# Own buffers and banks for the last batch's second layer, later wait for the first weights, and new places in the engine orders

## What was changed

A class `SecondLayer` holds the buffers of `second`; there are two, and batch 15 (`end=True`) uses the second one. Its scores, probabilities and their transposes lie in `E_first`, `E_work` and `EE`, the tiles of the inverse. Batch 15 also gets banks of its own (mostly those of the inverse) and own loads of context and mask, while batches 13 and 14 now use the banks and the waits of the loop. `x_T` of the first batch takes the wait for the first weights that stood ahead of TensorE's whole program. One scale matmul runs over 128 rows instead of 16, on a cleared tile. Nearly every number in the position tables is new; those of the head and of the last part that matter are shown.

```diff
+        second_layer = [SecondLayer("", sb("S1", HEADS, P), sb("P1", HEADS, P), sb("P1_T", HEADS, P)),
+                        SecondLayer("_end", E_first, E_work, EE)]
...
-                    second(c, h, at_last["second2"], True)
+                    second(c, h, at_last["second2"], True, True)
...
-        def scores1_bank(g):
-            return [*pre_bank, bank[1], bank[2]][g]
+        def second_bank(end):
+            return bank[0] if end else bank[1]
+        def scores1_bank(g, end):
+            return [core_bank[0], core_bank[1], bank[0], pre_bank[1]][g] if end else [*pre_bank, bank[1], bank[2]][g]
-        def P_T_bank(g, last):
-            return scores1_bank(g) if last else bank[1 + g % 2]
+        def P_T_bank(g, end):
+            return scores1_bank(g, end) if end else bank[1 + g % 2]
-        def up1_bank(i, last):
-            return [*pre_bank, bank[2]][i] if last else bank[2 - i % 2]
-        def down1_bank(i, last):
-            return [bank[1], *pre_bank][i] if last else bank[1 + i % 2]
+        def up1_bank(i, end):
+            return [core_bank[0], core_bank[1], pre_bank[0]][i] if end else bank[2 - i % 2]
+        def down1_bank(i, end):
+            return [bank[0], core_bank[0], core_bank[1]][i] if end else bank[1 + i % 2]
...
         HEAD_PE_AT = {
-                "before.x_T": (24,), "before.qkv": (29,), "before.scores": (48,), "before.A_T": (56, 57, 62, 68,),
-                "before.gram": (108, 162, 165, 169, 196, 230,), "before.colsum_T": (196,), "before.scale": (230,),
-                "warm.pulse": (3, 4, 14, 15, 17, 18, 36, 42, 43, 44, 45, 53, 85, 86, 101, 106, 217, 219, 220, 233, 235, 237, 238, 239,),
+                "before.x_T": (53,), "before.qkv": (75,), "before.scores": (80,), "before.A_T": (112, 121, 182, 232,),
+                "before.gram": (232, 233, 234, 235, 236, 237,), "before.colsum_T": (233,), "before.scale": (235,),
+                "warm.pulse": (10, 36, 43, 49, 50, 51, 52, 53, 55, 83, 107, 109, 110, 111, 121, 139, 163, 176, 178, 179, 210, 211, 212, 213,),
...
         LAST_PE_AT: second1
-                "second.xn_T": (184,), "second.logits": (188,), "second.up": (188, 189, 192,),
-                "second.down": (193, 194, 196,),
+                "second.xn_T": (192,), "second.logits": (193,), "second.up": (195, 196, 199,),
+                "second.down": (206, 207, 208,),
         LAST_PE_AT: finish1
-                ... "finish.hidden_T": (183, 190, 191,), "finish.down": (194,),
+                ... "finish.hidden_T": (192, 193, 195,), "finish.down": (200,),
...
         LAST_DVE_AT: second1
-                "second.weigh": (225, 226,), "second.sum": (227,), "second.x4": (228,),
+                "second.weigh": (223, 224,), "second.sum": (225,), "second.x4": (238,),
         LAST_DVE_AT: finish1
-                "finish.x2": (227,),
+                "finish.x2": (217,),
         LAST_DVE_AT: second2
-                "second.norm_stats": (228,), "second.norm": (229,), "second.q_v": (229,),
-                "second.copy": (229, 230, 231, 232,),
+                "second.norm_stats": (220,), "second.norm": (221,), "second.q_v": (224,),
+                "second.copy": (225, 226, 229, 230,),
...
         @block.tensor
-            pe.wait_ge(first_loaded, 16)
...
-            def transpose_x(p):
+            def transpose_x(p, first):
+                if first:
+                    pe.wait_ge(first_loaded, 16)
                 pe.wait_ge(pre_xn_ready, p + 1)
...
-                mm(pre_bank[1][:, P:P + HEADS], field("ones")[0:HEADS, :], scale_diag[0:HEADS, :],
-                   start=True, stop=True).then_inc(scale_ready, 1)
+                mm(pre_bank[1][:, P:P + HEADS], field("ones"), scale_diag[:], start=True, stop=True).then_inc(scale_ready, 1)
...
             def warm(h, at, last):
-                    if not last and at["warm.pulse"].index(h) == 0:
-                        pe.wait_ge(spreads_cleared, 1)
+                    if at["warm.pulse"].index(h) == 0:
+                        if last:
+                            pe.wait_ge(E_copied, STEPS * GROUPS * B)
+                        else:
+                            pe.wait_ge(spreads_cleared, 1)
```

More of the change, by code:

```diff
@@ L62, in both @@
         def both(name, *shape):
-            return [sb(f"{name}_{layer}", *shape) for layer in (0, 1)]
+            return [sb(f"{name}_{layer}", *shape) for layer in (0, 1, 2)]
         core_bank = [ctx.enter_context(nc.psum_tensor(f"core_bank{i}", [P, BANK], F32)) for i in range(CORE_BANKS)]
@@ L324, in build @@
         PE_AT = {
[L325 to L329, removed]
@@ L330, in build @@
-            "finish.down": (79,), "second.x_T": (3,), "second.qkv": (5,), "second.scores": (9,),
-            "second.P_T": (41, 46, 47, 48,), "second.P_v": (50,), "second.out": (51,), "second.xn_T": (60,),
-            "second.logits": (65,), "second.up": (66, 70, 71,), "second.down": (74, 76, 77,),
+            "core.Av_turned": (5,), "before.x_T": (15,), "before.qkv": (17,), "before.scores": (23,),
+            "before.A_T": (46, 48, 52, 59,), "before.colsum_T": (65,), "before.scale": (68,),
@@ new lines, in build @@
+            "before.gram": (71, 72, 73, 74, 77, 79,), "finish.u_E": (2, 5, 14, 18,), "finish.u_turned": (4, 10, 17,),
+            "finish.out": (21,), "finish.xn_T": (26,), "finish.logits": (31,), "finish.up_gate": (39, 52,),
+            "finish.up_linear": (45, 57,), "finish.up_shared": (63,), "finish.hidden_T": (70, 73, 74,),
+            "finish.down": (78,), "second.x_T": (4,), "second.qkv": (5,), "second.scores": (8,),
+            "second.P_T": (36, 39, 42, 45,), "second.P_v": (48,), "second.out": (49,), "second.xn_T": (61,),
@@ L333, in build @@
+            "second.logits": (68,), "second.up": (69, 70, 71,), "second.down": (74, 77, 78,),
         }
         ACT_AT = {
[L335 to L338, removed]
@@ L339, in build @@
-            "second.P_T": (41, 43, 44, 47,), "second.P_v": (47,), "second.xn_T": (57,), "second.gate_exp": (67,),
-            "second.relu": (67, 68, 69,),
+            "core.AvT": (5,), "core.Av_kept": (53,), "before.x_T": (13,), "before.q_k": (17,),
+            "before.exp": (28, 33, 39, 43,), "before.A_T": (46, 52, 57, 60,), "finish.u_E": (1, 7, 14,),
+            "finish.xn_T": (26,), "finish.gate_exp": (37,), "finish.tanh": (39, 52, 62,),
+            "finish.hidden_T": (70, 74, 75,), "second.x_T": (3,), "second.k": (5,), "second.exp": (11, 17, 18, 24,),
@@ L351, in build @@
[L351 to L352 removed]
+            "before.norm_stats": (4,), "before.norm": (9,), "before.v": (14,), "before.max": (22, 29, 30, 31,),
+            "before.inverse_sum": (34, 37, 41, 50,), "before.colsum": (57, 59, 60, 62,), "before.colmax": (64,),
+            "before.scale": (67,), "before.E_first": (68, 69, 71, 75, 78, 79,), "finish.u_turned": (0, 8, 13,),
@@ new lines, in build @@
+            "finish.X": (17,), "finish.x1": (17,), "finish.norm": (22,), "finish.logits": (31,),
+            "finish.swish": (41, 52, 64,), "finish.linear": (42, 55,), "finish.linear_shared": (64,),
+            "finish.gate_groups": (41,), "finish.gate_experts": (42,), "finish.x2": (78,), "second.norm_stats": (0,),
+            "second.norm": (0,), "second.q_v": (1,), "second.copy": (7, 8, 11, 12,), "second.max": (8, 11, 14, 15,),
+            "second.inverse_sum": (15, 18, 31, 35,), "second.x3": (50,), "second.norm3": (57,),
@@ L358, in build @@
-            "before.root": (36,),
+            "second.root_bo": (35,), "second.mask_k": (39,), "before.mask_k": (39,),
+            "second.normalise": (43, 64, 67, 68,), "before.normalise": (65, 68, 69, 71,), "finish.x_bo": (24,),
+            "finish.root": (63,), "finish.combine": (77, 79,), "second.root3": (77,), "second.fill": (35,),
+            "before.root": (39,),
         }
@@ L390, in build @@
             "second0": {
-                "second.x_T": (3,), "second.qkv": (6,), "second.scores": (9,), "second.P_T": (31, 36, 47, 49,),
-                "second.P_v": (51,), "second.out": (55,), "second.xn_T": (60,), "second.logits": (61,),
-                "second.up": (61, 62, 63,), "second.down": (82, 85, 94,),
+                "second.x_T": (2,), "second.qkv": (5,), "second.scores": (9,), "second.P_T": (37, 44, 49, 52,),
+                "second.P_v": (55,), "second.out": (56,), "second.xn_T": (62,), "second.logits": (63,),
@@ L394, in build @@
+                "second.up": (63, 67, 69,), "second.down": (97, 100, 114,),
             },
             "finish0": {
[L396 to L399, removed]
+                "finish.u_E": (1, 6, 15, 22,), "finish.u_turned": (2, 12, 16,), "finish.out": (29,),
@@ L400, in build @@
+                "finish.xn_T": (36,), "finish.logits": (39,), "finish.up_gate": (40, 51,),
+                "finish.up_linear": (44, 56,), "finish.up_shared": (62,), "finish.hidden_T": (87, 97, 101,),
+                "finish.down": (108,),
             },
             "second1": {
```

(111 more changed lines are left out.)

342 lines of the change are left out of this document (173 added, 169 removed).

## The computation

```python
# layer 0, per batch and head
V = scale * K.T                                   # K = softmax(q k^T), 128x128
for _ in range(6):
    KV = K @ V
    V = 0.25 * V @ (13*I - KV @ (15*I - KV @ (7*I - KV)))
x1 = x  + (kernel_1 @ V @ (kernel_3 @ v)) @ Wo + bo
x2 = x1 + moe16(layernorm(x1))
# layer 1
x3 = x2 + softmax(where(mask, q k^T / sqrt(8), -1e9)) @ v @ Wo.T + bo
x4 = x3 + moe8(layernorm(x3)) + shared(...)
```

## Where the time went without the edit

| | value |
|---|---|
| median of three runs | 1129.47 us |
| profiled execution: own time / span | 1130.38 us / 1128.6 us |
| TensorE matmul busy | 1095.8 us (97%) |
| VectorE / ScalarE / GpSimd busy | 828.5 (73%) / 714.4 (63%) / 289.2 us (26%) |
| chain that ended last, TensorE's share | 92% |
| granted TensorE clock, mean | 0.989 |

### Profiler output for the unedited kernel

How to read it: one execution, slowest core, us unless ns; L and a number is a source line. 1 busy time by engine, 2 the same in 40 slices (tenths; PEclk the granted TensorE clock), 3 DMA queues, 4 the chain that set the end, 5 groups by cost and what they waited for, 6 DMA issues and landing times.

```text
span 1128.6 us, 30010 instructions
## 1 busy us (share of the span) xinstructions
PE 1095.8 (97%) x10824; PEld 998.6 (88%) x10824; DVE 828.5 (73%) x2448; ACT 714.4 (63%) x2194; POOL 289.2 (26%) x394
## 2 busy tenths in 40 slices
PE   6999999999999999999999999999999999999786
PEld 5898989899898989989898998989899898998666
DVE  2566677777787877778777787878778787876565
ACT  3666585674848567484866749486574948656423
POOL 2101221231323123132312313131231313222231
PEclk8999999999999999999999999999999999999998
DMA  4000000000000000000000000000000000000000
GB/s 154 8 2 11 1 11 2 15 1 5 8 2 10 0 12 0 5 8 2 10 0 12 0 5 8 2 10 0 12 0 5 8 2 5 0 9 1 6 4 3
DMA packets 14154, 10.14 MB, mean 9 GB/s; under 512 B 3616, under 2 KB 13856, under 8 KB 13984
## 3 DMA queue, kind: packets, MB, share of 16 engines
q1 hardware_dynamic: 14112, 9.57, 2.7%
HBM read 8.52 MB, written 1.05 MB: 8 GB/s over the span
## 4 chain that ended last, share of the span: by engine, by line
PE 92%; DVE 4%; ACT 2%; POOL 1%; issue 0%; DMA 0%; POOLq 0%; SPq 0%; DVEq 0%; ACTq 0%
PE core_bank L585 26%; PE core_bank L583 25%; PE layer_bank L595 7%; PE pre_bank L658 5%; PE layer_bank L726 3%; PE layer_bank L835 3%; PE layer_bank L738 3%; PE layer_bank L822 2%; PE pre_bank L633 2%; PE layer_bank L744 2%; PE layer_bank L805 2%; PE pre_bank L794 1%; PE layer_bank L622 1%; PE layer_bank L719 1%; ACT P L906 1%; ACT A L906 1%
## 5 line engine op out<-in xcount | busy, mean ns | idle before, releaser
L585 PEld LDWEIGHTS core_bank<-F,EE 128*128 128x128 f32 x2560 | 314.3, 191 | 50.7 <-issue 40.6
L585 PE MATMUL core_bank<-F,EE 128*128 128x128 f32 x2560 | 343.5, 277 | 0.6 <-DVE F L1022 0.6
L583 PE MATMUL core_bank<-E_work 128*128 128x128 f32 x2048 | 265.6, 276 | 0.0
L583 PEld LDWEIGHTS core_bank<-E_work 128*128 128x128 f32 x2048 | 246.9, 192 | 10.9 <-issue 10.8
L896 ACT ACTIVATE EE<-core_bank 128x512 f32<-128x512 f32 x320 | 190.8, 608 | 86.4 <-PE core_bank L583 85.2
L1022 DVE SCALAR_TENSOR_TENSOR F<-E_work,core_bank 128x512 f32<-128x512 f32 x256 | 170.9, 682 | 66.9 <-ACT EE L896 62.8
L900 ACT ACTIVATE E_work<-core_bank 128x512 f32<-128x512 f32 x256 | 150.2, 615 | 66.3 <-PE core_bank L585 65.8
L1332 POOL TENSOR_TENSOR A<-A,rinv 128x512 f32<-128x512 f32 x64 | 66.0, 1042 | 176.7 <-DVE rinv L1058 176.7
L906 ACT ACTIVATE P<-S,negmax 128x128 f32<-128x128 f32 x256 | 99.2, 397 | 5.1 <-DVE negmax L1254 5.1
L1310 POOL TENSOR_TENSOR rstd_q<-mv_q,const_eps 128x1 f32<-128x1 f32 x16 | 3.1, 191 | 322.5 <-DVE mv_q L1030 322.5
L1085 DVE SCALAR_TENSOR_TENSOR E_first<-pre_bank,neg_scale,packed 128x128 f32<-128x128 f32 x244 | 71.1, 344 | 3.8 <-PE pre_bank L658 3.5
(11 more groups left out here) (205 smaller groups left out, 2078.6 us busy)
## 6 DMA issues: line engine op xcount, KB each, us to landing
packed<-weights_dram SPq DMA_DIRECT2D x1, 3577.0 KB, 14.0
x_pre<-x_dram SPq DMA_DIRECT2D x16, 64.0 KB, 1.8
ctxT_pre<-ctxT_dram SPq DMA_DIRECT2D x16, 64.0 KB, 1.7
x_post<-x_dram SPq DMA_DIRECT2D x16, 64.0 KB, 1.8
ctxT_post<-ctxT_dram SPq DMA_DIRECT2D x16, 64.0 KB, 1.8
out_dram<-x SPq DMA_DIRECT2D x16, 64.0 KB, 1.6
packed<-weights_dram SPq DMA_DIRECT2D x1, 387.0 KB, 3.3
mask_post<-mask_dram SPq DMA_DIRECT2D x16, 16.0 KB, 1.7
```

Source lines behind the costliest of these rows:

```text
L583: last = mm(out, src[:, hd, :], src[:, hd, :], start=True, stop=True)
L585: last = mm(out, EE[:, hd, :], F[:, hd, :], start=True, stop=True)
```

## Expected

TensorE was taken as busy throughout the middle 890 us, leaving gains only in head and tail: 4 + 2.8 = 6.8 us off 1129.5 gave 1122.7 us, range 1119.0 to 1127.0.

## Measured

Change in run time: -0.58%.

With the change the kernel takes 1124.32 us, the median of five runs (1121.77 to 1124.78); five runs of the kernel before, three of them those named above, give 1130.74 us (1129.02 to 1131.96). The ratio is 0.9942, with a 95% interval of 0.993 to 0.9955: faster by 0.6%. The forecast was 1122.7 us, with a range of 1119.0 to 1127.0.

What follows compares the result with a forecast made beforehand.

Steps and rivals of the forecast that it cites:

- Loop, forecast 0: Middle of the kernel: TensorE is busy in all of 890 us and no matmul is removed, so nothing is gained.
- The strongest way to the other side: Loop: TensorE stalls 0.8 us in some thirteen iterations, losing 10.4 us, about 1133 us; slower by over 0.3% had chance 0.06.
- Head, forecast 4 us: Start of the kernel: 2.7 us from moving the first-weights wait plus 1.3 us from moving eight pulses.
- The forecast's first step: Head: with the first-weights wait at the transpose of x, pulses run while weights load, giving about 2.7 us.
- The other 1.3 us: Head: eight pulses holding the chain 1.7 us move to where TensorE idles for A; 1.3 us of it counted.
- Last part, forecast 2.8 us: Tail: own buffers let batch 15's down-projection and x2 precede batch 14's weighing and reduction, gaining 2.8 us.
- x2 near 1090.5 us: Tail: with its down-projection going first, batch 15's x2 comes near 1090.5 us instead of 1093.37.

## Looking back

### Why the number was right and the loop was not

The kernel went from 1130.74 to 1124.32 us, ratio 0.9942 (0.993 to 0.9955), against a forecast of 1122.7 us. Four terms make up the outcome, and the forecast had only two of them. The two that it missed lie in the loop, where each is as large as what it did count, and they nearly cancel. That the total came within 1.6 us of the forecast is therefore luck: without the loss in the loop the kernel takes 1117.95 us, below the range of 1119.0 to 1127.0 us.

**Main cause.** The kernel is faster because its first core product comes 5.0 us earlier and because one small matmul in the loop now covers all 128 rows (about 4.5 us over the kernel), and the gain is small because one late operand in the loop takes about 6 us of it back. The operand is F, the factor of a step of the inverse that VectorE makes and TensorE multiplies next. By the traces the terms are: head -5.0 us, scale matmul over 128 rows about -4.5 us, late F about +6 us, last part -4.4 us between x2 (the sum that ends layer 0) of batch 14 and of batch 15, +0.4 us ahead of that and +1.6 us behind it. The head with the scale matmul, without the rest of the change, brings the kernel from 1131.16 to 1120.51 us (ratio 0.9907, 0.9891 to 0.9924). Two places of VectorE's order in the loop take more than half of that away again: with them put back, the changed kernel takes 1117.95 us (ratio 0.989, 0.9871 to 0.9908) instead of 1124.32.

**Loop, forecast 0.** The forecast said that TensorE is busy in all of the 890 us and no matmul is taken out, so that nothing is gained there, and its sum had no term for a loss either. This is the step that failed, and it failed twice.

First, busy is not the same as streaming. A matmul starts every 0.11 us in this loop, but the profile counts each as busy for about 0.27 us, so short breaks in the stream vanish in the overlap. The scale matmul read 16 rows while its neighbours used all 128. In the chain of work that ended last its two passes took 0.32 us and the six matmuls behind it 0.89 us; over 128 rows, with cleared rows added that do nothing, they took 0.13 and 0.79 us. That alone made the kernel 4.5 us faster in medians (1126.38 against 1130.87 us, ratio 0.9957, 0.994 to 0.9973), though it is more arithmetic. Beside this stands a rule of the Trainium skill, "TensorEngine Tiling (Array Packing)", section "Key Properties": "Changing tiling mode (not just tile) drains the TensorE". If a matmul over 16 rows runs in another tiling mode than its neighbours over 128, that rule would have it cost once on the way in and once on the way out. The trace fits this, with 0.19 us more on the matmul itself and 0.10 us more on the six behind it, but no row names the mode of a matmul, so the cost is shown here and its reason is not.

Second, the danger was named and left out of the sum. The strongest way to the other side was to be a stall of TensorE by 0.8 us in each of some thirteen iterations. The stall came, with about half that size: 0.42 us. In the new order VectorE issues the fourth F of a step behind a norm, which started at 547.05 us, took 0.90 us and ended at 547.95, and behind a maximum of 0.68 us. (What the norm needs from GpSimd was there at 546.80 us, so it did not wait for that.) F starts at 548.48 us, and TensorE, which would have gone on at 548.79 (four matmuls of 0.11 us after 548.34), goes on at 549.21. TensorE's view of waits showed 0.26 us for it, 3.3 us in the loop. That undercounts, because the idle time is taken from the end of the last matmul, which is 0.16 us later than the start that the next one would have had (0.27 - 0.11). The batch is the better measure: 64.35 us in the changed kernel and (987.8 - 29.4) / 15 = 63.89 us with the two places put back, 0.46 us in each of fifteen. Putting back the loop's places on all four engines brought no more (1118.67 us).

**Head, forecast 4 us, measured 5.0 at the first core product.** Such a reading moves by half a microsecond from one execution to another: two other kernels with the old head had that product at 32.36 and 32.37 us instead of 31.81. The forecast's first step was that TensorE's wait for the first weights (2.7 us) should stand at the first transpose and not ahead of the pulses. It behaved as said: the pulses now run while the weights load. Moved alone, the wait brought the first transpose from 7.28 to 4.93 us (2.35 of the 2.7 forecast) and the first core product from 31.81 to 28.09 us, because the first projection ran faster (0.49 instead of 0.80 us) and so did the first gram matmuls (18 of them in 2.42 instead of 3.30 us, at a granted clock of 0.93 instead of 0.68). Its time was 1127.04 us, ratio 0.9968 (0.9955 to 0.998). The other 1.3 us have the forecast's size but not its reason, which was that eight pulses move to where TensorE idles for A, the softmaxed scores. In their new places, ahead of the last two groups of transposes of A, pulses still hold the chain that ended last, for 2.35 and 0.89 us. What is gained is that the column sum is turned behind 6 gram matmuls instead of 24, and the scale is spread behind 18 instead of 30 and six pulses, so that VectorE's first scaled copy starts at 24.92 instead of 29.93 us. This was read from the traces; no run isolates it.

**Last part, forecast 2.8 us, by the traces 4.4 us minus 0.4 and 1.6 us, or 2.4 us.** The forecast had batch 15's down-projection and x2 go ahead of batch 14's weighing and sum, on buffers of its own. The mechanism was right: x2 of batch 15 is at 1086.22 instead of 1093.37 us, and the weighing and sum follow it. With the new order but the old shared buffers and bank the kernel took 1132.16 us (ratio 1.0009, 1.0 to 1.0019): x2 came earlier, at 1091.50 us, but the next transpose waited for batch 14's output until 1097.28 us, although its own input was ready at 1093.87. With own buffers but an old order it took 1129.34 us, 5 us more than the changed kernel, and x2 was at 1091.09 instead of 1086.22 us; in that order TensorE also idled 1.78 us for batch 14's input. So in these kernels each half needs the other. Whether own buffers are the only way is open: the last read of the shared bank had ended at 1093.38 us, and a wait for that in place of the output was not tried.

The size had two faults. The forecast put x2 near 1090.5 us, by moving the down-projection up to 1088.85, when its input had been copied before the change. But 1088.85 and the projection's 2.17 us give 1091.0 us, which is about what the order alone reached. And in the whole change the input itself is copied earlier, at 1083.75 us. The 1.6 us given back behind x2 (36.8 instead of 35.2 us to the end) are not shown to be a price of the buffers. Two kernels with the same last part and a faster loop needed 35.1 us there, and the kernel with nothing but the wider scale matmul, whose last part is the old one, needed 36.3 us. In the changed kernel that stretch has its transposes of P (the probabilities of layer 1) behind pulses at the lower clock, granted 0.66 from 1100 to 1105 us: from the first to the last of the four groups it takes 4.7 us, against 3.3 us at a granted clock of 1.00 in the kernel with the two places put back. What decides on which matmuls the lower clock falls was not tried. The whole last part, added to a kernel with the new head and the old loop order, brought it from 1120.51 to 1118.67 us (ratios to the kernel before 0.9907 and 0.9893, with intervals that overlap): 1.8 us, less than forecast.

### What to carry to other kernels

In a loop bound by TensorE, measure the time per batch between two equal points of the trace. Busy share and the view of waits both hide breaks shorter than a matmul's own latency; here 100% busy had room for 0.3 us per batch. Look for matmuls with few rows between full ones, and try them over all rows on a cleared tile. When an in-order engine feeds TensorE, keep the operand that TensorE needs next ahead of work that can wait. And time each region of a large change on its own, as a good total can hide a loss as large as the gain. Own buffers for the last batch paid here only together with an order that uses them; look first whether a narrower wait on the shared one would do.

### What the runs showed of the hardware

- A matmul over 16 rows (two passes) between matmuls over 128 cost 0.29 us more than the same over 128 rows: 0.19 us on itself, 0.10 us on the group behind it.
- A late operand cost TensorE 0.42 us where its idle time shows 0.26 us.
- VectorE's norm of 128x128 took 0.90 us in the changed loop and 0.34 us with the two places put back. In the slow case GpSimd's 1.04 us product began at 546.77 us, 0.28 us ahead of the norm, and ended at 547.81; the norm ended at 547.95. The Trainium skill, "SBUF — State Buffer", section "Who interferes with whom", describes a port pair that VectorE and GpSimd share and hold exclusively: a VectorE instruction with two inputs in SBUF contends with a GpSimd instruction that reads SBUF. The 0.90 us fit this, but no run here isolates it.
